# Attention and routed experts on one core: new routing groups at the end, gate arithmetic moved, value placements of later batches behind a wait

## The edit

The last routing groups become 12 and 4 tiles. The Newton steps of the second layer norm become a stage of their own (`rsqrt2`). Gate values are computed in `gates_of`, apart from the masks that the ranks need. In the last group the one-hots are compared on VectorE, except half of the `put` tiles. Value placements of batches 1 to 3 wait for the exponentials of tile 16b - 11, and the first weight maxima for the last scores. Ranks and costs of the list scheduler change.

```diff
-RG = [16, 16, 16, 8, 4, 2, 2]
+RG = [16, 16, 16, 12, 4]
...
 def values_place(k):
...
-                after=[("v16", "lo"), ("c_vb", b)])
+                after=[("v16", "lo"), ("c_vb", b), ("e", TPB * b - 11) if b else None])
...
+        def rsqrt2(G):
...
+            after = [("l2a", t1 - 1), back("st_s", G, 2), ("c_i", 7), ("n2m", G - 1) if G else None]
+            v, y, h, o = nw2[:, 0, 0:n], nw2[:, 1, 0:n], nw2[:, 2, 0:n], stt[:, G % 2, 0:n, 0]
+            ops = rsqrt_ops(v, y, h, mv2[:, t0:t1, 1], o)
+            for i, fn in enumerate(ops[0:3] if n > 8 else ops):
+                do("dve", fn, after=after, mark=("n2w", G, i))
...
+            if n > 8:
+                for i, fn in enumerate(rsqrt_pool(v, y, h, o)):
+                    do("pool", fn, after=after, mark=("n2p", G, i))
...
 def choose(G):
...
             do("dve", lambda e: e.tensor_tensor(dd[:, 0:n], dd[:, 0:n], stt[:, G % 2, 0:n, 0], ALU.mult),
-               after=after + [("dd", G, 0)], mark=("dd", G, 1))
+               after=[("n2m", G), ("dd", G, 0)], mark=("dd", G, 1))
...
 def choose2(G):
...
+            do("dve", lambda e: e.tensor_scalar(vd[:, 0:n, 1], ex[:, 0:n], 0.0, None, ALU.is_gt), after=[("ex", G)],
+               mark=("vd", G))
...
+        def gates_of(G):          # den, gw, gd and the store of stt, before in choose2
...
 def onehot(G):
...
+            if R == len(RG) - 1:
+                for j in range(TG):
+                    row = rowf[:, R % 2, j0 + j, :]
+                    for k in range(2):
+                        do("dve", lambda e, j=j, k=k, row=row: e.tensor_scalar(
+                            pick[:, G % 2, j, k, :], iota[:, :], row[:, k:k + 1], None, ALU.is_equal),
+                           after=[("sx", R), back("inv", G, 2)], mark=("pickv", G) if j and k else ("pickv", G, j, k))
+                return
...
 def value(t):
...
+            eng = "dve" if R == len(RG) - 1 and j else "pool"
...
 def prep_max(e, m):
...
-                   after=[("l_w", m, e)], mark=(f"w{m}a", e, k))
+                   after=[("l_w", m, e)] + ([] if e else [("cl", T - 1, 1)]), mark=(f"w{m}a", e, k))
...
-        moved = [0.0]
+        moved = [22.0]
```

More of the change, by code:

```diff
@@ L46 @@
     "output_split": 28.0, "factors": 9.28, "out_factor": 29.0, "keys_mm": -3.12, "keys_bias": -2.8,
[L47 to L54, removed]
+    "values_mm": 4.1, "values_copy": 11.32, "emb_center": 20.48, "zero_v": -1.93, "numbers": 31.0,
+    "ln1_stats": -6.54, "rsqrt1": 17.94, "ln1_apply": 18.24, "add_bo": 22.74, "tx": -4.11, "tx_hi": 26.0,
+    "tx_lo": 19.9, "q_mm": 29.38, "q_hi": -27.75, "q_lo": 37.39, "s_mm": 47.47, "s_max": 82.86, "s_sum": 78.49,
+    "p_norm": 80.36, "p_hi": 80.45, "p_lo": 24.82, "p_T": 105.11, "pv_mm": 101.04, "o_hi": 82.88, "o_lo": 72.54,
+    "o_mm": 72.59, "residual": 94.24, "t2": 108.61, "t2_copy": 106.55, "logits": 130.25, "choose": 126.29,
+    "choose2": 100.97, "rsqrt2": 83.51, "gates_of": 142.27, "rank": 143.25, "rank2": 147.06, "onehot": 194.91,
+    "value": 184.83, "invert": 184.01, "load_w1": 300.0, "load_w2": 300.0, "prep": 400.0, "s_sub": 64.76,
+    "s_min": 66.71, "s_exp": 72.85, "load_x": 70.23, "load_s": 12.21, "store_o": 84.42, "store_x": 74.15,
 }
@@ L58 @@
     "tx_lo": 0.65, "q_mm": 1.4, "q_hi": 0.87, "q_lo": 0.76, "s_mm": 0.42, "s_max": 0.45, "s_sub": 0.9, "s_min": 1.32, "s_exp": 1.32,
-    "s_sum": 0.75, "p_norm": 2.28, "p_hi": 1.2, "p_lo": 2.28, "p_T": 2.8,
+    "s_sum": 0.75, "p_norm": 2.28, "p_hi": 1.2, "p_lo": 2.5, "p_T": 2.8,
     "pv_mm": 1.15, "o_hi": 0.78, "o_lo": 0.76, "o_mm": 2.7, "residual": 0.0, "t2": 0.5, "t2_copy": 0.6,
-    "logits": 0.95, "choose": 0.16, "choose2": 0.16, "rank": 0.1, "rank2": 0.16, "onehot": 2.2, "value": 1.35, "invert": 0.1,
+    "logits": 0.95, "choose": 0.16, "choose2": 0.16, "rsqrt2": 0.2, "gates_of": 0.2, "rank": 0.1, "rank2": 0.16, "onehot": 2.2, "value": 1.2, "invert": 0.1,
     "place0": 1.45, "place1": 0.6, "query_max": 2.5, "query_split": 0.16, "values_place": 0.5,
@@ L76 @@
 MOVE = {"l_x": 1.0, "l_s": 1.0, "st_o": 1.0, "st_x": 1.0, "pT": 3.6, "l_w": 7.0, "st_s": 0.4}
-SPREAD = {"choose": 2.5, "choose2": 2.5, "rank2": 2.5}
-EACH = {"rsqrt1", "choose", "choose2", "rank", "rank2", "invert"}
+SPREAD = {"rsqrt2": 2.5, "choose": 2.5, "choose2": 2.5, "rsqrt2": -17.50, "gates_of": 62.50, "gates_of": 2.5, "rank2": 2.5}
+EACH = {"rsqrt1", "rsqrt2", "gates_of", "choose", "choose2", "rank", "rank2", "invert"}
 PAIRS = [(g, c) for g in range(4) for c in range(GK * g // P, (GK * (g + 1) - 1) // P + 1)]
@@ L86 @@
     "p_setup": "c_z c_i c_w c_vb",
-    "v_route": "lgc m8 ix n2w dd ef oh den gw vd mask gd cumr pm cum pk pi hc hcf row sx",
+    "v_route": "lgc m8 ix dd ef oh den gw vd mask gd cumr pm cum pk pi hc hcf row sx",
     "v_stats": "lns lna l2s l2a nw nwr1 acc top up idx",
-    "v_weights": "w1a w1x w1s w1lo w2a w2x w2s w2lo gs gt",
+    "v_late": "n2m n2w", "v_weights": "w1a w1x w1s w1lo w2a w2x w2s w2lo gs gt",
     "a_weights": "w1hi w2hi",
@@ L829, in logits @@
                    mark=("lg", t) if k == 3 else None)
+        def rsqrt2(G):
+            t0, t1 = r_span[G]
+            n = t1 - t0
+            after = [("l2a", t1 - 1), back("st_s", G, 2), ("c_i", 7), ("n2m", G - 1) if G else None]
[3 more added lines that the diff above has]
+                do("dve", fn, after=after, mark=("n2w", G, i))
+                after = [("n2w", G, i)]
+                yield
+            if n > 8:
+                for i, fn in enumerate(rsqrt_pool(v, y, h, o)):
+                    do("pool", fn, after=after, mark=("n2p", G, i))
+                    after = [("n2p", G, i)]
+                    yield
+            do("dve", lambda e: e.scalar_tensor_tensor(stt[:, G % 2, 0:n, 1], mv2[:, t0:t1, 0], -1.0,
+                                                       stt[:, G % 2, 0:n, 0], ALU.mult, ALU.mult),
+               after=after, mark=("n2m", G))
         def choose(G):
@@ L836, in choose @@
             do("dve", lambda e: e.tensor_copy(lg[:, 0:n, :], bM[:, 0:n * E].rearrange("p (j e) -> p j e", j=n)),
-               after=[("lg", t1 - 1), ("sx", G - 1) if G else None], mark=("lgc", G))
+               after=[("lg", t1 - 1)] + ([("sx", G - 1), ("gd", G - 1, 1)] if G else []), mark=("lgc", G))
             free["M"] = ("lgc", G)
@@ L851, in choose @@
             yield
[L852 to L863, removed]
             do("dve", lambda e: e.tensor_tensor(dd[:, 0:n], dd[:, 0:n], stt[:, G % 2, 0:n, 0], ALU.mult),
-               after=after + [("dd", G, 0)], mark=("dd", G, 1))
-            do("dve", lambda e: e.scalar_tensor_tensor(stt[:, G % 2, 0:n, 1], mv2[:, t0:t1, 0], -1.0,
-                                                       stt[:, G % 2, 0:n, 0], ALU.mult, ALU.mult),
-               after=after, mark=("n2w", G, "m"))
+               after=[("n2m", G), ("dd", G, 0)], mark=("dd", G, 1))
             yield
@@ L883, in choose2 @@
             n = RG[G]
-            two = lambda a: a[:, 0:n, :].rearrange("p j k -> p (j k)").unsqueeze(2).to_broadcast([P, 2 * n, E])
-            flat = lambda a: a[:, 0:n, :, :].rearrange("p j k e -> p (j k) e")
+            do("dve", lambda e: e.tensor_scalar(vd[:, 0:n, 1], ex[:, 0:n], 0.0, None, ALU.is_gt), after=[("ex", G)],
+               mark=("vd", G))
+            yield
+            do("dve", lambda e: e.tensor_tensor(oh[:, 0:n, 1, :], oh[:, 0:n, 1, :],
+                                                vd[:, 0:n, 1].unsqueeze(2).to_broadcast([P, n, E]), ALU.mult),
+               after=[("vd", G), ("oh", G, 0)], mark=("oh", G, 1))
+            yield
+            do("dve", lambda e: e.tensor_tensor(mask[:, 0:n, :], oh[:, 0:n, 0, :], oh[:, 0:n, 1, :], ALU.add),
+               after=[("oh", G, 1)], mark=("mask", G))
+        def gates_of(G):
+            n = RG[G]
+            own = pm[:, 8:8 + n] if n <= 8 else pm[:, 0:n]
+            flat = lambda a: a.rearrange("p j k e -> p (j k) e")
+            two = gw[:, 0:n, :].rearrange("p j k -> p (j k)").unsqueeze(2).to_broadcast([P, 2 * n, E])
             do("dve", lambda e: e.tensor_scalar(den[:, 0:n], ex[:, 0:n], 1.0, None, ALU.add), after=[("ex", G)],
@@ L893, in choose2 @@
             yield
-            do("dve", lambda e: e.tensor_scalar(vd[:, 0:n, :], gw[:, 0:n, :], 0.0, None, ALU.is_gt),
-               after=[("gw", G, 1)], mark=("vd", G))
+            do("dve", lambda e: e.tensor_tensor(flat(own), flat(oh[:, 0:n]), two, ALU.mult),
+               after=[("gw", G, 1), ("oh", G, 1)], mark=("gd", G, 0))
             yield
[L897 to L905, removed]
+            do("dve", lambda e: e.tensor_tensor(stt[:, G % 2, 0:n, 2:2 + E], own[:, :, 0, :], own[:, :, 1, :],
                                                 ALU.add), after=[("gd", G, 0)], mark=("gd", G, 1))
@@ L936, in rank2 @@
                 do("dve", lambda e, k=k: e.tensor_tensor(pm[:, 0:n, k, :], oh[:, 0:n, k, :], pos, ALU.mult),
-                   after=[("pos", G), ("gd", G, 1)], mark=("pm", G, k))
```

(16 more changed lines are left out.)

## What the kernel has to compute

```python
x = x + xattn(layernorm(x), ctx_768)      # x: 4 x 2048 x 512, context: 4 x 77 x 384, 16 heads of 32
x = x + ffn(layernorm(x))

# xattn: q = x @ Wq + bq; k, v = ctx @ Wk + bk, ctx @ Wv + bv
attn = softmax(clip(q @ k.T * scale, -1e4, 1e4));  return (attn @ v) @ Wo + bo

# ffn: 8 experts, top 2, capacity 1024 of 8192 tokens
weights = softmax(top-2 of (x @ expert_embeddings.T), others -inf)
ones = (weights > 0)
cap_ones = where(cumsum(ones, axis=0) <= 1024, ones, 0)     # rank of a token in its expert
vals, idx = top_k((weights * cap_ones).T, 1024)
tokens = x[idx];  out = relu(tokens @ W1.T) @ W2.T * vals
final = zeros.at[idx].add(out)
```

## Where the time went without the edit

| | |
|---|---|
| time, median of 3 runs | 1592.76 us (1592.43 to 1600.99) |
| the profiled execution: time, span | 1595.06 us, 1593.3 us |
| TensorE busy | 1429.1 us (90%) |
| VectorE, ScalarE, GpSimd busy | 1006.6, 832.2, 861.5 us |
| mean granted TensorE clock | 0.939 of full |
| chain that ended last, by engine | PE 73%, DVE 10%, issue 5%, SPq 4%, POOL 4%, DMA 3%, ACT 2% |
| of it the SyncE queue at line 493 (value placements) | 3% |
| list of tokens complete, first expert product | 886.9 us, 911.6 us |

### One profiled run, no edit

How to read it: one execution, slowest core, us unless ns; L and a number is a source line. 1 busy time by engine, 2 the same in 40 slices (tenths; PEclk the granted TensorE clock), 3 DMA queues, 4 the chain that set the end, 5 groups by cost and what they waited for, 6 DMA issues and landing times.

```text
span 1593.3 us, 23700 instructions
## 1 busy us (share of the span) xinstructions
PE 1429.1 (90%) x8681; PEld 871.0 (55%) x8681; DVE 1006.6 (63%) x2013; ACT 832.2 (52%) x1476; POOL 861.5 (54%) x899
## 2 busy tenths in 40 slices
PE   6657999999999899798868199999999999999996
PEld 2434777777777678576745044444444444444442
DVE  5746888998678877778887235554545454545431
ACT  3544777778887698756855334242415151515120
POOL 2355888879998799577956341414151414242301
PEclk8777999999999899988978599999999999999999
DMA  6126878776654466635543665556474646464401
GB/s 210 33 57 142 202 189 187 177 164 163 134 130 117 95 142 149 166 86 118 120 121 107 102 195 144 148 144 174 123 192 117 187 122 181 135 173 132 109 27 40
DMA packets 320542, 217.18 MB, mean 136 GB/s; under 512 B 260825, under 2 KB 261209, under 8 KB 320426
## 3 DMA queue, kind: packets, MB, share of 16 engines
q1 hardware_dynamic: 303891, 164.93, 42.8%
q0 software_dynamic: 15360, 50.66, 11.1%
q10 hardware_dynamic: 1175, 0.07, 0.0%
HBM read 105.62 MB, written 50.86 MB: 98 GB/s over the span
## 4 chain that ended last, share of the span: by engine, by line
PE 73%; DVE 10%; issue 5%; SPq 4%; POOL 4%; DMA 3%; ACT 2%; POOLq 0%; DVEq 0%; ACTq 0%
PE ps L1271 21%; PE ps L1289 21%; PE ps L633 7%; PE ps L751 7%; PE ps L772 7%; PE ps L669 4%; SPq L493 3%; PE ps L826 2%; PE ps L600 1%; POOL ph L734 1%; PE ps L795 1%; DVE sm L712 1%; DMA xs<-x 1%; POOL put L985 1%; DVE sd L694 1%
## 5 line engine op out<-in xcount | busy, mean ns | idle before, releaser
L1271 PE MATMUL ps<-xT,w1s 128*128 128x512 f16 x1536 | 336.0, 381 | 27.4 <-DMA xT<-xh 25.2
L1289 PE MATMUL ps<-w2s,hT 128*128 128x512 f16 x1536 | 332.8, 379 | 0.0
L1277 ACT ACTIVATE hT<-ps 128x512 f16<-128x512 f32 x128 | 76.0, 597 | 366.2 <-PE ps L1271 257.3
L1271 PEld LDWEIGHTS ps<-xT,w1s 128*128 128x128 f16 x1536 | 150.5, 98 | 211.4 <-issue 32.2
L1289 PEld LDWEIGHTS ps<-w2s,hT 128*128 128x128 f16 x1536 | 150.4, 98 | 181.1
L1299 POOL DMA_INDIRECT out_dram<-ys,idx x64 | 71.2, 1113 | 277.9 <-DVE ys L1294 277.9
L633 PE MATMUL ps<-xnT,wqh 128*128 128x256 f16 x1536 | 191.9, 280 | 11.4 <-DVE xnT L613 8.8
L734 POOL TENSOR_TENSOR ph<-sd,ph 128x1232 f16<-128x1232 f32 x64 | 161.8, 2528 | 42.1 <-ACT ph L730 34.9
L1279 DVE SCALAR_TENSOR_TENSOR hT<-ps,hT 128x512 f16<-128x512 f32 x128 | 87.3, 689 | 150.8 <-ACT hT L1277 95.5
L669 PE MATMUL ps<-kb,qT 128*128 128x308 f16 x768 | 139.9, 307 | 41.4 <-DVE sd L694 28.4
L772 PE MATMUL ps<-woh,oT 128*128 128x512 f16 x768 | 174.8, 384 | 1.1 <-ACT part L650 0.7
(11 more groups left out here) (178 smaller groups left out, 2263.1 us busy)
## 6 DMA issues: line engine op xcount, KB each, us to landing
xs<-x SPq DMA_DIRECT2D x64, 256.0 KB, 2.9
xt<-x SPq DMA_DIRECT2D x64, 256.0 KB, 3.3
out_dram<-x SPq DMA_DIRECT2D x64, 256.0 KB, 3.3
xrow_dram<-x SPq DMA_DIRECT2D x64, 256.0 KB, 3.7
stage<-w1T SPq DMA_DIRECT2D x8, 2048.0 KB
stage<-w2T SPq DMA_DIRECT2D x8, 2048.0 KB, 8.3
wqf<-wq SPq DMA_DIRECT2D x1, 1024.0 KB, 7.4
wof<-wo SPq DMA_DIRECT2D x1, 1024.0 KB, 11.6
```

The costliest lines, as they stand in the source:

```text
L1271: do("pe", lambda q, k=k, a=a, b=b, i=i, last=last: q.matmul(hb[z][:, :], w1s[e % 2][:, a, k, ic * P:(ic + 1) * P], xT[:, 4 * b + k, cols] ...
L1289: do("pe", lambda q, k=k, a=a, b=b, i=i, last=last: q.matmul(yb[z][:, :], hT[:, a, k, s * P:(s + 1) * P], w2s[e % 2][:, b, k, :], start=(k ...
```

## On the chip

Run time went down by 3.2%.

The kernel after takes 1542.87 us, the median of 4 runs (1537.29 to 1550.61), against 1593.28 us before, the median of 4 (1592.43 to 1600.99): a ratio of 0.968, 95% interval 0.962 to 0.973. The profiled executions have spans of 1539.2 and 1593.3 us.

The account below looks back on a forecast made before the run. It took TensorE to bound the kernel once attention runs, and to starve before that behind SyncE's queue. Sum: 1592.8 - 20 + 4 - 2.5 - 2 = about 1572 us, range 1558 to 1586.

Parts of the forecast that it names:

- The late transposes: At the start, first transposes come 21 us late behind value placements in SyncE's queue; holding 75 back gives -20 us.
- +4 us for the placements in the full stretch: The 75 held placements still take about 66 us of SyncE between transposes and loads; 4 us charged.
- The forecast of the last 16 tiles: Merging 8 and 4 tiles into 12 moves GpSimd's value work behind the last transposes, -2 us.
- The last chain: Last logits to last positions: twelve Newton and three gate operations leave, two more tiles add about 0.7 us; net -2.5 us.
- the second pair: In the last chain, two pairs rather than one, about balanced by comparing the last one-hots on VectorE.
- the pile of one-hots: Risk of merging groups into 12 tiles: 24 one-hots pile up before the last group; no size given.
- The rival of the forecast: Bunched placements before a transpose stop TensorE 12 us three times, late start half recovered: 1615 us; slower by over 0.5%: 0.05.

## Afterwards

### Why the prediction was wrong

It forecast 1572 us, range 1558 to 1586, and the kernel took 1542.87. The direction was right and the size was not: a gain of 20.8 us was forecast and 50.4 us were measured.

**What caused the gain.** Of the parts that were tried alone on the kernel before, the main cause is that the value placements of later batches no longer stand in SyncE's queue ahead of the first transposes. Moved alone, with every other engine's list untouched, they bring the token list forward by 24.1 of the 54.1 us between the two traces; by the time of the whole kernel they are worth 13.7 us, 0.8%, where the full change has 3.2%. The other half is gained in the last 16 tiles, which take 184.0 us instead of 215.1 us from the residual of tile 46 to that of tile 63. The placements have no part in it: with them put back, this stretch of the kernel after takes 184.4 us. The first weight maxima behind the last scores are worth 9 to 10 us of it (8.9 us when added to the kernel before, 9.8 us when taken from the kernel after), the new groups 6.5 us when added and 21.2 us when taken away, and the new ranks and costs 5.8 us when taken away. Counted at the token list the amounts differ: the maxima 5.7 and 6.3 us, the groups 0.4 and 17.3 us, the ranks and costs 29.5 us when taken away, while the two waits (of the placements and of the maxima) with the new ranks and costs, on the old routing functions and groups, give only 16.2 us. These do not add up, and no part has a price of its own.

**The late transposes (forecast -20 us for the start, +4 us for the placements in the full stretch).** The mechanism was right. Tile 0's softmax halves were ready at 89.1 us and transposed at 109.9 us; the forecast took this gap of 21 us as the whole gain. With the placements moved alone, the transpose went out at 88.7 us and the first residual came 25.8 us earlier. The forecast was too small for two reasons. The same queue carried the loads of `xs`, which held up later tiles: VectorE's waits for them, 19.8 us, went, and tile 2's halves were ready 16.9 us earlier. And the new ranks and costs, which the forecast did not price, have tile 0's halves ready about 10 us earlier: 78.8 us in the kernel after and 76.7 us with the placements put back, but 88.6 us with the placements moved alone and 88.1 us in the kernel after with the old ranks and costs. The first residual moved by 32.6 us in all. 7 of them were given back by tile 46, where 4 had been charged. The net was -25.6 us against a forecast of -16 us.

**The forecast of the last 16 tiles (-2 us) is the step that failed.** They gave 31.1 us between the residuals of tiles 46 and 63. The forecast looked at GpSimd's one-hots only, and read TensorE's bound from 200 to 250 us, where it is full. In 660 to 887 us it was busy for 175.4 of 227 us at a granted clock of 0.84, and that row was not priced. The idle time fell by 14.3 us, and the busy time by 13.7 us, some 9 us of it as the clock rose to 0.89. The largest single stop there, 11.8 us behind a reduction over partitions, stood in the trace, and the wait that moves it stood in the diff; the forecast named it nowhere. Its -2 us stood for the new groups, for which this stretch shows 6.5 us when they are added and 21.2 us when they are taken away.

**The last chain (forecast -2.5 us) went the other way.** From the last residual to the list it takes 17.3 us instead of 14.6. The Newton steps had indeed been planned ahead of the last choice, but the list of VectorE also holds the additions of the 12-tile group, and these wait for their one-hots. Timeline of the kernel after:

```profile
820.62 0.18 DVE L856 COPY lg<-ps 128x32 f32<-128x32 f32 x1
...
822.76 0.17 DVE L543 SCALAR_TENSOR_TENSOR stt<-nw 128x4 f32<-128x4 f32 x1
...
824.96 0.21 DVE L892 TENSOR_TENSOR oh<-oh,vd 128x32 f32<-128x32 f32 x1
...
825.75 0.37 PE L1016 MATMUL ps<-put,pick 128*128 128x64 f16 x4 [1.88 <-POOL put L1005]
826.15 0.23 DVE L1020 TENSOR_TENSOR acc<-ps,acc 128x64 f32<-128x64 f32 x1 [0.99 <-PE ps L1016]
826.29 0.18 DVE L896 TENSOR_TENSOR mask<-oh 128x32 f16<-128x32 f32 x1
...
832.32 0.23 DVE L1020 TENSOR_TENSOR acc<-ps,acc 128x64 f32<-128x64 f32 x1 [0.49 <-PE ps L1016]
```

The one-hots of the choice are masked at 825.2 us, and the mask, 0.18 us of work, has to wait until the addition of an older pair is through, which hangs on GpSimd's `put`. From the logits' copy to the last addition 11.9 us pass, for 9.6 us before: 1.1 us more up to the mask, 0.3 us in the ranks, and 0.9 us more from the positions to the last addition, where the forecast had the comparisons on VectorE balance the second pair. The last Newton step ends at 822.9 us, well inside the chain that it was to leave. The groups are what turned the sign. The kernel after with the old groups has a chain of 11.4 us, 3.2 us shorter than before and near the forecast's -2.5 us; the new groups add 5.8 us to that, and 6.0 us to the chain of the kernel before (20.6 for 14.6 us). The forecast had named the pile of one-hots as a risk and given it no price.

**The rival of the forecast** (placements sent in a bunch stop TensorE) did not come about in the kernel after, but it is real: in the kernel before with both waits and the new ranks and costs, 15 placements in a row made TensorE wait 8.5 us for a tile's load, and the lead of 32 us at tile 18 had shrunk to 2.7 us by tile 46. It struck the loads, not the transposes.

### What to carry to other kernels

A queue that issues small DMAs at 0.8 us each is an engine like any other: look at what stands in it ahead of the first thing that the busiest engine needs, and count everything behind it, loads too, not the one transfer that was late. Then ask which of two changes moved a mark: the first halves came 10 us earlier, VectorE's waits for loads went in the same trace, and yet a run with the queue alone freed shows that the one is not the cause of the other. Price every stretch in which the bounding engine is idle, at the granted clock of that stretch, and not only the stretch in which it is full. Where a list scheduler plans all engines, a change of one rank or one group moves work everywhere: judge it by marks along the trace (the residual of tile 0, 46, 63) and by the stretches between them, since the parts of such a change do not add up.

### What the runs showed of the hardware

A reduction over partitions on GpSimd takes 0.38 us, and among GpSimd's tensor operations it comes with idle time on both sides. Ahead of it 6.5 and 5.9 us pass in the kernel before. Of the 5.9 us all but 0.3 pass before its input is ready, so they run beside VectorE's maxima and not behind them; of the 6.5 us the last 2.5 pass with the input there. Behind it 6.8 and 6.9 us pass, and the kernel after shows 7.2 us and the kernel after with the old groups 6.6 us. Two reductions close together share both: in the kernel after 2.7 us lie between them. In the expert stage, where GpSimd otherwise gathers and scatters rows, the same reduction starts 0.1 us behind its input:

```profile
1005.29 0.16 DVE L1027 TENSOR_REDUCE scr<-amx 128x1 f32<-128x4 f32 x1
...
1005.55 0.35 POOL L1030 PARTITION_ALL_REDUCE scr<-scr  x1 [3.04 <-DVE scr L1027]
...
1006.28 1.08 POOL L1228 DMA_INDIRECT xg<-xrow_dram,gix  x1 [0.38 <-issue]
```

By these rows the idle time belongs to the change between kinds of work on GpSimd and not to the reduction. The Trainium skill, page "GPSIMD Engine Reference", section 1.1 Terminology, speaks of loadable kernel libraries that are brought in by DMA at run time; that this is what the idle time is would fit, but no run here shows it: from 669.3 to 676.0 us, behind the first reduction, the trace has no DMA packet at all.

Small VectorE operations took up to 7.3 us where their like take 0.16 us. Timeline of the kernel before, 788 to 797 us:

```profile
788.63 7.34 DVE L541 TENSOR_TENSOR nw<-nw 128x8 f32<-128x8 f32 x1
...
793.71 2.24 POOL L725 TENSOR_TENSOR sd<-sd,rr 128x1232 f32<-128x1232 f32 x1
...
796.01 0.17 DVE L542 SCALAR_TENSOR_TENSOR nw<-nw 128x8 f32<-128x8 f32 x1
```

GpSimd ran without a gap from 788.7 to 795.95 us, and the product of two 128x8 tiles ended at 795.97. The Trainium skill, page "SBUF — State Buffer", section "SBUF: two separate sides", says that VectorE and GpSimd lock one pair of ports for a whole instruction, and that an operation with two SBUF inputs is among those that wait for it. The trace agrees in kind: the operation has two SBUF inputs and ended with GpSimd's run of work. It outlasted six GpSimd instructions in a row, so its wait was not over with one instruction. TensorE stopped 4.5 us for the scores behind it. The new kernel has stalls too, the longest in its last tiles 3.60 us at 783.7 us; that operation reads one SBUF tile, and whether its wait is the same is not shown.

The same kernel before took 1593 us on one chip and 1600 to 1610 us on the chips of the experiments. The experiments' traces have it in the expert stage, in part as waits of TensorE for "issue" (6 to 16 us for 2 us). It is not the chip alone: on one chip these waits were 15.6 us in one kernel and 7.0 us in another. The cause stays open.
